# An interaction tower with the batch in four chunks of 16 rows instead of two of 32

## The edit

Four chunks of 16 rows (256 columns), units of four tiles (1,024 columns as before) and a written-out sequence in which the three layers of neighbouring chunks alternate. x is selected straight in fp32, stored by ScalarE's queue, and its high and low parts, stacked in one tile, give the shifted copies with one matmul each. More tiles of layers 1 and 2 are used whole. TensorE starts on the high parts of a unit before the low ones are there.

```diff
-CHUNK_ROWS = 32
+CHUNK_ROWS = 16
 CHUNKS = ROWS // CHUNK_ROWS
 COLS = CHUNK_ROWS * DIM
@@ -34,8 +33,7 @@
 REP = 3
 RF = REP * FIELDS
 SLOTS = -(-CHUNK_ROWS // REP)
+SLOT_ROWS = [min(REP, CHUNK_ROWS - REP * i) * FIELDS for i in range(SLOTS)]
...
+UNIT = 4
+UNITS = L12_TILES // UNIT
+L0_UNIT = 2
+L0_UNITS = -(-L0_TILES // L0_UNIT)
+LAST = UNITS - 1
...
 LOWS = {
-    (0, 0): "WWWP", (0, 1): "WPPW",
-    (1, 0): "WPVPWPVPPV", (1, 1): "WPVPWPVPPV",
-    (2, 0): "WPVPWPPVPV", (2, 1): "WPVPWPPVPV",
+    (0, 0): "WWWW", (0, 1): "WWWW", (0, 2): "PPPP", (0, 3): "PPPP",
+    (1, 0): "WVVVV", (1, 1): "WVVPV", (1, 2): "WPPPP", (1, 3): "WPPPP",
+    (2, 0): "WPPPP", (2, 1): "WPPPP", (2, 2): "WPPPP", (2, 3): "WPPPV",
 }
...
+SEQUENCE = ("00:0 00:1 00:2 00:3 10:0 10:1 10:2 10:3 01:0 01:1 10:4 01:2 01:3 "
+            "11:0 02:0 20:0 02:1 11:1 02:2 20:1 02:3 11:2 20:2 11:3 20:3 11:4 20:4 "
+            "12:0 03:0 21:0 03:1 12:1 03:2 21:1 03:3 12:2 21:2 12:3 21:3 12:4 21:4 "
+            "13:0 13:1 22:0 13:2 13:3 22:1 13:4 22:2 22:3 22:4 "
+            "23:0 23:1 23:2 23:3 23:4")
+ORDER = [unit(int(s[0]), int(s[1]), int(s[3])) for s in SEQUENCE.split()]
...
+SELECT_BEFORE = {1: PLACE[1, 0, 2], 2: PLACE[1, 1, 0], 3: PLACE[1, 1, 2]}
+SHIFT_BEFORE = {(1, 0): PLACE[1, 0, 3], (1, 1): PLACE[1, 0, 3], (1, 2): PLACE[0, 1, 1], (1, 3): PLACE[1, 0, 4],
+                (2, 0): PLACE[0, 2, 0], (2, 1): PLACE[0, 2, 0], (2, 2): PLACE[0, 2, 1], (2, 3): PLACE[0, 2, 2],
+                (3, 0): PLACE[1, 1, 4], (3, 1): PLACE[1, 1, 4], (3, 2): PLACE[0, 3, 0], (3, 3): PLACE[0, 3, 1]}
+COPY_BEFORE = {1: PLACE[1, 0, 3], 2: PLACE[0, 2, 0], 3: PLACE[1, 1, 3]}
+OUT_LAG = {(0, 0): 0, (1, 0): 1, (0, 1): 0, (1, 1): 2, (0, 2): 1, (2, 0): 2, (1, 2): 2, (0, 3): 1, (2, 1): 2,
+           (1, 3): 2, (2, 2): 2, (2, 3): 0}
+W2_SPLIT_BEFORE = PLACE[0, 1, 0]
+W0_SPLIT_BEFORE = PLACE[1, 1, 0]
+TOWER_BEFORE = PLACE[2, 3, 3]
+WARM_UP = 12
...
+        def shift_bank(c, g):
+            return shift_banks[(USES * c + 1 + g) % 2]
+        def x_bank(c):
+            return shift_banks[USES * c % 2][:, 0, :]
...
+            n = len(SPLIT_TILES)
+            sp.dma_start(w_raw[1], w1[:, 0:n, :]).then_inc(w_split_in[1], 16)
+            sp.dma_start(w_whole[1][:, :, :], w1[:, n:, :]).then_inc(w_whole_in[1], 16)
+            def load(c, q):
+                t0, t1 = q * UNIT, min((q + 1) * UNIT, PAIRED_TILE)
+                for i in range(2):
+                    sp.dma_start(x_spread[i * HALF:(i + 1) * HALF, c, t0:t1, :],
+                                 x_dram[c, 2 * t0 + i:2 * t1 + i - 1:2, :].partition_broadcast(HALF)
+                                 ).then_inc(x_spread_in[c][q], 16)
+                if q == LAST:
+                    sp.dma_start(x_spread[:, c, PAIRED_TILE, :],
+                                 x_dram[c, FIELDS - 1, :].partition_broadcast(P)).then_inc(x_spread_in[c][q], 16)
             for c in range(CHUNKS):
-                sp.wait_ge(x_rep_ready, c + 1)
-                sp.dma_start(x_dram[c], x_rep[0:FIELDS, c, :]).then_inc(x_stored, 16)
-                if c == 1:
-                    sp.wait_ge(w_lo_ready, 3)
                 sp.wait_ge(x_stored, 16 * (c + 1))
...
-                    if c == 0 and q == 1:
-                        sp.wait_ge(gathers_done[1], 16 * SLOTS)
...
+                if c == 2:
+                    sp.wait_ge(w_lo_ready[1], 1)
+                    sp.wait_ge(w_lo_ready[2], 1)
+                if c == 3:
+                    sp.wait_ge(w0_added, 1)
+                    sp.wait_ge(circle_ready, 1)
+                for q in range(UNITS):
+                    load(c, q)
+                    if (c, q) == (0, 1):
+                        sp.dma_start(w_raw[2], w2[:, 0:n, :]).then_inc(w_split_in[2], 16)
+                        sp.dma_start(w_whole[2][:, :, :], w2[:, n:, :]).then_inc(w_whole_in[2], 16)
...
-                for i in range(SLOTS):
+                for i, n in enumerate(SLOT_ROWS):
                     nc.gpsimd.indirect_dma_start(
-                        out=gathered[:, c, i * DIM:(i + 1) * DIM], out_offset=None, in_=tables,
-                        in_offset=bass.IndirectOffsetOnAxis(ap=rows_sb[:, c * SLOTS + i:c * SLOTS + i + 1], axis=0),
+                        out=gathered[0:n, c, i * DIM:(i + 1) * DIM], out_offset=None, in_=tables,
+                        in_offset=bass.IndirectOffsetOnAxis(
+                            ap=rows_sb[0:n, c * SLOTS + i:c * SLOTS + i + 1], axis=0),
                     ).then_inc(gathers_done[c], 16)
...
-            def gathered_high(c):
-                act.wait_ge(gathers_done[c], 16 * SLOTS)
-                nc.scalar.activation(gathered_hi[:, c, :], gathered[:, c, :], ACT.Copy).then_inc(gathered_hi_made, 1)
+            def x_high(c):
+                act.wait_ge(x_rep_ready, c + 1)
+                act.wait_ge(hl_cleared, 1)
+                nc.scalar.activation(x_hl[0:FIELDS, c, :], x_rep[0:FIELDS, c, :], ACT.Copy).then_inc(x_hi_made, 1)
+            def store_x(c):
+                act.dma_start(x_dram[c], x_rep[0:FIELDS, c, :]).then_inc(x_stored, 16)
...
-            def gathered_low(c):
-                dve.wait_ge(gathered_hi_made, c + 1)
-                nc.vector.tensor_tensor(gathered_lo[:, c, :], gathered[:, c, :], gathered_hi[:, c, :].bitcast(F32),
-                                        ALU.subtract).then_inc(gathered_lo_made, 1)
             def copy_x(c):
                 dve.wait_ge(x_selected, c + 1)
-                nc.vector.tensor_copy(x_rep[0:R0, c, :], xk[c][0:R0, :]).then_inc(x_rep_ready, 1)
-            def split_low(k, raw, w_hi, w_lo):
-                dve.wait_ge(w_hi_ready, k + 1)
-                nc.vector.tensor_tensor(w_lo[:, :, :], raw, w_hi[:, :, :].bitcast(F32),
-                                        ALU.subtract).then_inc(w_lo_ready, 1)
+                nc.vector.tensor_copy(x_rep[0:R0, c, :], x_bank(c)[0:R0, :]).then_inc(x_rep_ready, 1)
+                dve.wait_ge(x_hi_made, c + 1)
+                nc.vector.tensor_tensor(x_hl[LOW_ROW:HL, c, :], x_rep[0:FIELDS, c, :],
+                                        x_hl[0:FIELDS, c, :].bitcast(F32), ALU.subtract).then_inc(x_lo_made, 1)
...
+            split_low(1, w_raw[1], w_lo[1], w_hi[1])
             copy_x(0)
...
-            def select(c, bank, first, n):
-                cols = bank[0:n, :].rearrange("p (b d) -> p b d", d=DIM)
+            def bank_free(c, g):
+                if g >= 1:
+                    if g == 1:
+                        pe.wait_ge(x_rep_ready, c + 1)
+                    else:
+                        pe.wait_ge(products_made, PLACE[0, c, g - 2] + 1)
+                elif c > 0:
+                    pe.wait_ge(products_made, PLACE[0, c - 1, L0_UNITS - 2 + (g + 1)] + 1)
+            def select_x(c):
+                pe.wait_ge(gathers_done[c], 16 * SLOTS)
+                bank_free(c, -1)
+                cols = x_bank(c)[0:R0, :].rearrange("p (b d) -> p b d", d=DIM)
                 for r in range(REP):
                     k = len(range(r, CHUNK_ROWS, REP))
...
+                    last = nc.tensor.matmul(cols[:, r:r + REP * (k - 1) + 1:REP, :], field_sel[:, r, :],
+                                            gathered[:, c, 0:k * DIM].rearrange("p (i d) -> p i d", d=DIM),
+                                            start=True, stop=True)
+                last.then_inc(x_selected, 1)
             def shift_x(c, g):
...
+                pe.wait_ge(x_lo_made, c + 1)
+                bank_free(c, g)
+                for k, t in enumerate(ORDER[PLACE[0, c, g]].tiles):
+                    last = nc.tensor.matmul(shift_bank(c, g)[0:L0_ROWS[t], k, :],
+                                            circle_r[:, REP * t:REP * t + L0_ROWS[t]], x_hl[:, c, :],
+                                            start=True, stop=True)
                 last.then_inc(shift_made, 1)
...
             def accumulate(i):
                 layer, c, g, tiles, low = ORDER[i]
                 zc = z[layer, c]
+                n = rows_of(i)
+                end = L0_TILES - 1 if layer == 0 else L12_TILES - 1
+                if g == 0 and reads_before((layer, c)):
+                    pe.wait_ge(z_out[Z_BANK[layer, c]], reads_before((layer, c)))
                 if low == "W" or paired(i):
                     pe.wait_ge(products_made, i + 1)
-                if low != "W" and not paired(i):
+                    for k, t in enumerate(tiles):
+                        if layer > 0 and t == PAIRED_TILE:
+                            continue
+                        w = w0_sb[0:n, t, :] if layer == 0 else w_whole[layer][:, WHOLE_TILES.index(t), :]
+                        last = nc.tensor.matmul(zc, w, product_of(i)[:, k, :], start=(t == 0), stop=(t == end))
+                else:
+                    pe.wait_ge(his_made, his_until(i))
+                    for k, t in enumerate(tiles):
+                        s = t if layer == 0 else SPLIT_TILES.index(t)
```

(147 more changed lines are left out.)

338 lines of the change are left out of this document (123 added, 215 removed).

## The computation

```python
e = jnp.stack([tbl_0[ids[:, 0]], ..., tbl_38[ids[:, 38]]], axis=1)
...
    for idx, (W, b) in enumerate(params):
        z = jnp.einsum('bhd,bkd,hks->bsd', x0, xk, W) + b[None, :, None]
        z = jax.nn.relu(z)
        if idx != n_layers - 1:
            half = z.shape[1] // 2
            xk = z[:, :half, :]
            direct.append(z[:, half:, :])
        else:
            direct.append(z)
    logit = jnp.sum(jnp.concatenate(direct, axis=1), axis=-1)
...
h = jnp.concatenate([z, dense_ctx], axis=1)
h = jnp.maximum(h @ W_top1 + b_top1, 0.0)
h = jnp.maximum(h @ W_top2 + b_top2, 0.0)
y = h @ W_top3
```

## The kernel as it stood

| | us |
|---|---|
| time, median of 3 runs (lowest, highest) | 146.93 (146.37, 147.02) |
| span of the profiled execution, core 0 (cores 138.4 to 143.4) | 143.4 |
| busy TensorE / its weight loads | 108.7 / 73.6 |
| busy VectorE / ScalarE / GpSimd | 84.2 / 52.8 / 84.9 |
| DMA moved | 15.83 MB, mean 110 GB/s |

### One profiled run, no edit

How to read it: one execution, slowest core, us unless ns; L and a number is a source line. 1 busy time by engine, 2 the same in 40 slices (tenths; PEclk the granted TensorE clock), 3 DMA queues, 4 the chain that set the end, 5 groups by cost and what they waited for, 6 DMA issues and landing times.

```text
span 143.4 us, 1180 instructions; the slowest of 8 cores (138.4 to 143.4 us)
## 1 busy us (share of the span) xinstructions
PE 108.7 (76%) x414; PEld 73.6 (51%) x414; DVE 84.2 (59%) x77; ACT 52.8 (37%) x61; POOL 84.9 (59%) x49
## 2 busy tenths in 40 slices
PE   0000399976569999899719659959999999999964
PEld 0000278943169567556404347446665657588553
DVE  0000660531916979865086285599999999992030
ACT  3200462000231572684022822533977274810041
POOL 2778887773430299996006606593799779991000
PEclk9999999999995699999965865999999999987999
DMA  4699830159079999807999999000730000000000
GB/s 107 168 209 228 283 108 4 29 104 191 8 154 222 218 214 195 187 19 190 216 211 214 215 211 183 16 0 0 196 109 0 0 0 0 5 0 0 0 0 0
DMA packets 8383, 15.83 MB, mean 110 GB/s; under 512 B 1243, under 2 KB 2041, under 8 KB 8378
## 3 DMA queue, kind: packets, MB, share of 16 engines
q1 hardware_dynamic: 7674, 15.59, 48.5%
q0 software_dynamic: 704, 0.17, 1.1%
HBM read 15.60 MB, written 0.16 MB: 110 GB/s over the span
## 4 chain that ended last, share of the span: by engine, by line
DMA 30%; POOL 24%; PE 18%; SPq 11%; issue 7%; DVE 6%; ACT 1%; DVEq 0%
POOL gathered L322 16%; DMA x_spread<-x_dram 13%; DMA x_dram<-x_rep 12%; SPq L302 9%; POOL lows L269 8%; DVE products L440 4%; DMA gathered<-in_tables,rows_sb 4%; PE z L541 4%; PE z L551 3%; PE z L552 3%; PE z L553 3%; SPq L298 1%; DVE lows L269 1%; DMA ids_sb<-in_ids_bases 1%; PE shifted L557 1%
## 5 line engine op out<-in xcount | busy, mean ns | idle before, releaser
L269 POOL TENSOR_TENSOR lows<-products,highs 128x1024 fp32r<-128x1024 f32 (+2 forms) x23 | 60.2, 2637 | 35.6 <-ACT highs L347 35.5
L440 DVE TENSOR_TENSOR products<-x_spread,xk_z 128x1024 f32<-128x1024 f32 x40 | 47.0, 1212 | 15.2 <-issue 11.4
L347 ACT ACTIVATE highs<-products 128x1024 fp32r<-128x1024 f32 (+3 forms) x35 | 35.0, 999 | 55.5 <-DVE products L440 54.5
L322 POOL DMA_INDIRECT gathered<-in_tables,rows_sb x22 | 24.5, 1111 | 8.9 <-issue 6.4
L562 PE MATMUL shifted<-w_hi 119*128 119x512 f32 x25 | 8.4, 509 | 16.7 <-ACT w_hi L376 16.7
L551 PE MATMUL xk_z<-highs,w_hi 128*128 128x512 f32 x28 | 14.2, 507 | 5.2 <-DVE lows L269 4.5
L551 PE MATMUL z<-highs,w_hi 128*128 128x512 f32 (+2 forms) x33 | 15.6, 473 | 2.8 <-POOL lows L269 2.7
L562 PEld LDWEIGHTS shifted<-w_hi 119*128 119x128 f32 x25 | 6.4, 260 | 18.3 <-ACT w_hi L376 16.7
L552 PE MATMUL z<-highs,w_lo 128*128 128x512 f32 (+2 forms) x33 | 13.6, 413 | 0.0
L553 PE MATMUL z<-lows,w_hi 128*128 128x512 f32 (+2 forms) x33 | 13.5, 409 | 0.0
L269 DVE TENSOR_TENSOR lows<-products,highs 128x1024 fp32r<-128x1024 f32 x8 | 13.3, 1667 | 0.0
(11 more groups left out here) (63 smaller groups left out, 128.2 us busy)
## 6 DMA issues: line engine op xcount, KB each, us to landing
x_spread<-x_dram SPq DMA_DIRECT2D x16, 512.0 KB, 12.6
x_spread<-in_w SPq DMA_DIRECT2D x2, 960.0 KB
x_spread<-x_dram SPq DMA_DIRECT2D x4, 384.0 KB, 18.7
x_spread<-in_w_top SPq DMA_DIRECT2D x2, 512.0 KB, 4.2
w_whole<-in_w SPq DMA_DIRECT2D x2, 320.0 KB
x_spread<-x_dram SPq DMA_DIRECT2D x2, 256.0 KB, 17.3
w_sb<-in_w_upper SPq DMA_DIRECT2D x1, 416.5 KB
x_spread<-in_w_lower SPq DMA_DIRECT2D x1, 416.5 KB
```

The lines of the kernel that those rows point to most:

```text
L269: return engine.tensor_tensor(lo, u, hi.bitcast(F32), ALU.subtract)
L322: nc.gpsimd.indirect_dma_start(out=gathered[:, c, i * DIM:(i + 1) * DIM], out_offset=None, in_=tables, in_offset=bass.IndirectOffsetOnAxis ...
L347: nc.scalar.activation(dst, src, ACT.Copy).then_inc(his_made, 1)
L440: nc.vector.tensor_tensor(product_of(i), spread, x.unsqueeze(1).to_broadcast([n, len(tiles), COLS]), ALU.mult).then_inc(products_made, 1)
```

## Timing with the edit

New time over old: 1.193, so slower.

The changed kernel takes 174.54 us (median of six runs, 174.09 to 175.78) against 146.98 us (145.16 to 148.01) for the kernel before: ratio 1.193, 95% interval 1.182 to 1.204, 27.6 us slower. The profiled execution ran 174.37 us, its slowest core's span is 172.6 us.

The account below looks back on a forecast made before the run. Broadcasts would stop setting the pace and TensorE would bound the kernel: start 21, TensorE's 87 us at about 87% (100 us), tail 8, a span near 129, measured 3.5 above: about 132 us, 8 times in 10 between 123 and 142.

Parts of the forecast that it names:

- the 13 us that my sum left for all waits: Up to the tower: TensorE's 87 us of work, at about 87%, was to take 100 us.
- TensorE's 87 us at about 87%, 100 us: From the start up to the tower: TensorE sets the pace, busy for about 87% of 100 us.
- the tail: End of the kernel, after TensorE's work up to the tower: 8 us.
- my estimate of 0.137: Layers 1 and 2: a matmul of 256 columns starts every 0.137 us, so 96 split tiles x 3 take 39.5 us.
- Start 21: Start of the kernel: first store near 21 us, broadcasts at about 23.5 us, no later gather holding the queue.
- The strongest slower case: Broadcasts: 1 KB packets take as long as 2 KB ones, 105 GB/s, kernel about 151 us; slower in all 0.11.
- broadcasts end near 81 us: Broadcast loads: about 11.8 MB with w2 at 205 GB/s take 57 us, to near 81 us.

## Afterwards

### Why the prediction was wrong

I forecast 132 us, with a range of 123 to 142; the kernel took 174.5 us, where the kernel before took 147.0.

**The main cause, as far as runs show it: the written order of work with its assignment of low parts makes the engines wait for each other, far longer than the 13 us that my sum left for all waits.** With the stop at the start (below) removed from both, by loading w2 early and gathering chunk 0's rows alone, the changed order took 168.1 us, and the same kernel with each stage whole and the low parts shared between GpSimd and VectorE 155.1 us: 13.0 us of the 27.6. A stage is one layer of one chunk, five units of four tiles. Two parts of it:

- *GpSimd's low parts, some 7 to 8 us.* A low part of 128 x 1,024 costs GpSimd 2.4 us and VectorE alone 1.2, and the change gives GpSimd every one of them in nearly every stage of the second half: three, with a short one of 0.75 us for the paired tile, some 8 us a stage, where the five products take VectorE 6. VectorE idled meanwhile (busy for 19.9 of 36.2 us between the 24th and the last of its 40 large products). With the low parts shared alone the kernel took 168.9 us, 5.6 us less; in the profiles the stretch from the same stage's end near 88 us to the end of the kernel fell from 84.3 to 77.0 us. On top of whole stages the sharing took 8.1 us off the span of the die without the stop (158.9 to 150.8).
- *The order, some 4 us.* Layer 1 of a chunk, layer 0 of the next and layer 2 of the one before end together, and the layer 1 and layer 2 that come next need what has just ended: products waited 26.7 us for xk on the slowest core (11.2 of them at the start), and xk 23.8 us for the last matmuls. With whole stages alone products no longer waited for xk, and the kernel took 170.6 us. On cores without the stop the span was 158.9 us with whole stages and 162.6 with the changed order; the second figure is from the kernel with w2 early and one chunk gathered, so the 4 us between them are an estimate.

**"TensorE's 87 us at about 87%, 100 us" is the step that failed.** I had found, rightly, that the broadcasts would no longer set the pace, and concluded that TensorE would. It was not: from the first store (22.4 us) to the last matmul of layer 2 (164.7 us on the slowest core) the kernel took 142.3 us where I had 100; TensorE was busy for 107.5 of them and idle for 34.8, and the start and the tail (7.9 us) came out within 1.4 us. Its work was not undercounted in passes: a pass of 256 columns starts every 0.117 us at full clock, below my estimate of 0.137, so 96 tiles of three passes are 33.7 us and not 39.5. But all of it was counted at the full clock. The granted clock was lower in 20 of 40 slices (9 before), and at the lower of its two levels, 1.2 GHz, a pass starts every 0.21 us: waits cost twice, once as idle time and once as a slower clock behind it. Matmuls put into the idle stretches made the middle, from the 4th to the 24th of VectorE's large products, 5.8 us shorter on the median core (69.1 to 63.3). This overlaps with the two parts above, as an order with fewer waits also keeps the clock up (on either die 0.89 with whole stages and shared low parts against 0.86 to 0.87 in the changed order, both without the stop).

**"Start 21" was right for the store and missed what follows it.** The first store was issued at 22.4 us, the broadcasts went out from 23.9 us (I had 23.5). Then the cores stood: on one die ScalarE or VectorE until about 38 us on a wait that the trace puts down to something remote, on the other until the third broadcast, behind w2, landed near 40 us. With w2 early and only the first of four chunks gathered the 4th large product of VectorE started at 39.4 to 40.6 us instead of 47.0, and the kernel took 168.1 us: about 6 us of the loss (ratio 1.151 against 1.193). w2 early alone gave 174.5 us, as the other die still stood; holding the third and later broadcasts until all gathers were done left the stop as well. So it needs the later chunks' gathers in that stretch; whether their transfers or the work of making them, is open.

**The strongest slower case was not what happened.** Packets of 1 KB taking as long as those of 2 KB would have given 105 GB/s and 151 us. The broadcasts ran at 219 GB/s from 50 to 60 us, as fast as before, and products' waits for them fell from 11.4 to 1.3 us on the slowest core. By the Trainium skill, "DMA: Bandwidth & Descriptors", Specifications, a transfer needs at least 512 B for line rate; the trace agrees at 1 KB. My "broadcasts end near 81 us" failed all the same (the last was issued at 98.1 us), because the stores of the later chunks follow the compute, but this is no longer on the path.

**What stays open.** In ratios to the kernel before the loss is 1.193; without the stop 1.151; with whole stages and shared low parts as well 1.058. That last kernel's 155.1 us against 146.2 on the same chip leave 8.8 us, and it does without 18 of 24 gathers that the kernel before makes in full. About 6 us of the rest lie ahead of the 24th product (it starts at 103.6 us, before at 97.5), 3 behind it. TensorE's idle time is by then nearly that of before (37.0 us against 34.7); its busy time is 116.8 us against 108.7. This may be the clock (13 slices below 9 tenths against 9); no run isolates it. The 606 matmul records that replace 414 don't look like the cause: at the full clock, back to back, two passes of 256 columns take 2 x 0.117 = 0.23 us from start to start, as one of 512 did.

### What to carry to other kernels

When a resource leaves the path, don't hand the path to the engine with the largest sum of work: walk the new order stage by stage, and ask of each stage what its first operation needs and when the last operation of the stage before ends; where several stages end together, everything behind them waits. Price the helpers per stage (here 3 x 2.4 and 0.75 us of GpSimd against 5 x 1.2 us of VectorE's products), and compare them with the stage's time on the main engine before giving one of them nearly all the work. Halving the chunk doubled the number of such hand-overs here, so count the granted clock at what idle stretches leave of it.

### What was not expected of the hardware

- The stop near 38 us. On three or four cores of one die ScalarE or VectorE stands idle for 4 to 16 us in a wait that the trace puts down to something remote, and goes on at last between 34.0 and 38.5 us, in every profiled kernel here with the gathers of all four chunks. On core 1 of the changed kernel ScalarE stood for 15.5 us, the last 7.1 of them after TensorE's last matmul for it (31.2 us); in the kernel with extra matmuls in TensorE's idle stretches VectorE of core 5 stood for 14.3 us though the matmuls that it needs had ended by 24.6. With 18 of the 24 gathers left out it is gone on both dies. Neither an earlier w2 nor holding the third and later broadcasts removes it. The kernel before has a shorter one on cores 0 to 3: VectorE waits for 3.1 to 5.5 us and goes on between 33.9 and 36.7 us. Core 3 of it (us in total, times, longest):

```profile
DVE products L440 <- remote: 5.9, 2, 5.5
```

- VectorE's subtraction x_hl, 0.42 us elsewhere, took 2.39 us beside a low part of GpSimd. Timelines of core 1 of the changed kernel, VectorE and then GpSimd:

```profile
47.27 0.42 DVE L433 TENSOR_TENSOR x_hl<-x_rep,x_hl 39x256 fp32r<-39x256 f32 x1 [0.48 <-ACT x_hl L353]
...
91.13 2.39 DVE L433 TENSOR_TENSOR x_hl<-x_rep,x_hl 39x256 fp32r<-39x256 f32 x1 [1.54 <-ACT x_hl L353]
```

```profile
90.87 2.37 POOL L272 TENSOR_TENSOR lows<-products,highs 128x1024 fp32r<-128x1024 f32 x1 [3.03 <-ACT highs L370]
```

  It ends 0.28 us after GpSimd's operation (93.52 against 93.24). The Trainium skill, "SBUF — State Buffer", SBUF: two separate sides, says that VectorE and GpSimd share a pair of ports as an exclusive lock, which a VectorE operation with two inputs in SBUF needs as well while GpSimd's reads SBUF: it waits for the whole of GpSimd's. The trace agrees, and so do the large products, whose xk lies in PSUM: beside GpSimd's low parts they took 1.20 to 1.22 us as ever. So a low part moved to VectorE isn't always 1.2 us: in the kernel with whole stages and shared low parts 11 of them took 1.50 us in the mean.
- The clock of a whole fp32 unit: the same eight matmul records took 3.75 us at the lower of the two clocks (1.2 GHz), behind an idle stretch of TensorE, and 1.73 us at the higher (2.4 GHz).
